# Attention stage of a macaron block: token statistics two batches ahead, token transposes ahead of the routing's

## The diff under test

SyncE loads the rows of batch n+1 in step n, where it loaded those of batch n, ahead of the store of batch n-2. DVE computes the token statistics of batch n+2 at the end of step n, between the routing's statistics and the routing's shift, where it computed those of batch n+1 at the start of step n. PE makes the token transposes of batch n+1 at the end of step n, ahead of the routing's transposes. DVE's loop covers one pair of steps where it covered two; the rest is written out.

```diff
@@ SyncE
             def attention_traffic(n, h, r):
-                load_x1(n, h, r)
+                if r < NBAT - 1:
+                    load_x1(n + 1, h if r % 2 == 0 else h + 1, r + 1)
                 store_x2(n - 2, h - 1, r - 2)
 
-            steps(sp, 2, 2, NBAT, NBAT, attention_traffic)
+            load_x1(2, 1, 2)
+            steps(sp, 2, 2, NBAT - 2, NBAT, attention_traffic)
@@ TensorE
+            def tokens_T(n, h, r):
+                if r >= 2:
+                    pe.wait_ge(s_x2, 2 * (n - 1))
+                for j in range(NJ):
+                    pe.wait_ge(s_axn, NJ * n + j + 1)
+                    for k in range(KD):
+                        mm = nc.tensor.transpose(ps[:, k, j * P:(j + 1) * P],
+                                                 a_xn[:, j, k * P:(k + 1) * P], ident[:, :])
+                mm.then_inc(s_atp, 1)
+
             def attend(n, h, r):
                 early, late, placed = r < NBAT, 1 <= r <= NBAT, r >= 2
                 b, rb = n - 1, r - 1
-                if early:
-                    if r >= 2:
-                        pe.wait_ge(s_x2, 2 * (n - 1))
-                    for j in range(NJ):
-                        pe.wait_ge(s_axn, NJ * n + j + 1)
-                        for k in range(KD):
-                            mm = nc.tensor.transpose(ps[:, k, j * P:(j + 1) * P],
-                                                     a_xn[:, j, k * P:(k + 1) * P], ident[:, :])
-                    mm.then_inc(s_atp, 1)
+                if r == 0:
+                    tokens_T(0, 0, 0)
...
                 if r == NBAT:
                     keep_warm(7, WARM_TAIL[2])
+                if r < NBAT - 1:
+                    tokens_T(n + 1, h if r % 2 == 0 else h + 1, r + 1)
                 if late:
                     if early:
                         pe.wait_ge(s_f, KD * (n + 1))
@@ VectorE
-                if r < NBAT - 1:
-                    norm_stats(n + 1, hn, r + 1)
+                if r == 0:
+                    norm_stats(1, 0, 1)
                 if late:
                     dve.wait_ge(s_kvps, b + 1)
...
                     route_stats(NBAT + b, NBAT // 2 + hb, NBAT + rb)
+                if r < NBAT - 2:
+                    norm_stats(n + 2, h + 1, r + 2)
+                if late:
                     route_shift(NBAT + b, NBAT // 2 + hb, NBAT + rb)
                     route_low(NBAT + b, NBAT // 2 + hb, NBAT + rb)
...
-            steps(dve, 0, 3, NBAT - 1, NBAT + 2, attend)
+            steps(dve, 0, 3, NBAT - 3, NBAT + 2, attend)
```

## The computation

```python
# x: 8 batches of 512 rows, 256 wide; 8 experts, hidden 1024, capacity 640
x = x + 0.5 * ffn(layernorm(x), wg, w1, b1, w2, b2)     # top-1 gate, relu experts
x = x + attn(layernorm(x), Wq, bq, Wk, bk, Wv, bv, Wo, bo, R)
x = x + 0.5 * ffn(layernorm(x), wg, w1, b1, w2, b2)

# attn, 16 heads of 16
q, k, v = split(x @ Wq.T + bq), split(x @ Wk.T + bk), split(x @ Wv.T + bv)
feature(t) = exp(t/4 @ R - 0.5 * sum((t/4)**2))
kv  = feature(k).T @ v                                  # per batch and head
out = feature(q) @ kv / (sum(feature(q)) + 1e-8)
return merge(out) @ Wo.T + bo
# gate: softmax(tokens @ wg), argmax, position by running count, dropped over capacity
```

## The kernel as it stood

| what | value |
| --- | --- |
| time, median of 3 runs | 807.42 us (806.85 to 808.51) |
| the profiled execution | 808.75 us, span 806.7 us |
| PE busy | 719.5 us (89%) |
| PE weight load busy | 554.1 us (69%) |
| DVE busy | 515.6 us (64%) |
| ACT busy | 382.6 us (47%) |
| POOL busy | 271.6 us (34%) |
| chain that ended last | PE 54%, DVE 21%, issue 9%, POOL 6%, ACT 5% |
| token transposes (L911) | first at 327.0, last at 501.7 us |
| mean granted clock of PE | 0.981 of full speed |

### Profiler output for the unedited kernel

One profiled execution on the slowest core, in us unless ns is written; L12 is line 12 of the kernel. 1 busy time (PEld: TensorE's weight loads), 2 busy tenths in 40 slices (PEclk: granted clock), 3 DMA queues, 4 the chain that ended last, 5 costly groups with the idle time before them and its releaser, 6 DMA issues.

```text
span 806.7 us, 15934 instructions
## 1 busy us (share of the span) xinstructions
PE 719.5 (89%) x5903; PEld 554.1 (69%) x5903; DVE 515.6 (64%) x1176; ACT 382.6 (47%) x616; POOL 271.6 (34%) x245
## 2 busy tenths in 40 slices
PE   3457799999999999999999999986999999999993
PEld 3443587787787777577776777753687777778873
DVE  5890467767757762566668676754657766876751
ACT  4740446535733750545464546422734743654550
POOL 3377223442352342101233223224052343344242
PEclk9999799999999999999999999998999999999997
DMA  9982994342332101701220110112132432333000
GB/s 304 328 283 100 321 343 153 108 160 74 123 133 76 40 21 51 253 11 60 73 79 22 46 52 33 54 54 71 62 125 73 144 111 66 130 111 118 7 1 1
DMA packets 63659, 88.24 MB, mean 109 GB/s; under 512 B 5485, under 2 KB 56049, under 8 KB 63416
## 3 DMA queue, kind: packets, MB, share of 16 engines
q1 hardware_dynamic: 56696, 74.05, 28.0%
q0 software_dynamic: 6912, 13.51, 4.9%
HBM read 59.20 MB, written 38.04 MB: 121 GB/s over the span
## 4 chain that ended last, share of the span: by engine, by line
PE 54%; DVE 21%; issue 9%; POOL 6%; ACT 5%; DMA 2%; SPq 1%; DVEq 0%; POOLq 0%; ACTq 0%
PE ps L867 18%; PE ps L881 18%; PE ps L886 9%; PE ps L775 6%; POOL routed L535 3%; DVE w_lo L1182 3%; DVE xs L1167 2%; DVE r_st L1031 2%; DVE arena L1196 1%; ACT r_xn_both L618 1%; DVE rows L1341 1%; DVE a_st L1243 1%; POOL rows L519 1%; ACT r_xn_both L674 1%; DVE r_xT_lo L1048 1%
## 5 line engine op out<-in xcount | busy, mean ns | idle before, releaser
L674 ACT ACTIVATE arena<-ps,b_cols 128x640 f16<-128x640 f32 x128 | 101.7, 794 | 200.2 <-PE ps L867 120.1
L1196 DVE TENSOR_TENSOR arena<-r_xn_both,arena 128x640 f16<-128x640 f32 x128 | 124.0, 983 | 69.6 <-ACT r_xn_both L674 69.6
L867 PE MATMUL ps<-xT_hi,w_hi 128*128 128x320 f16 x512 | 112.1, 301 | 0.0
L867 PE MATMUL ps<-xT_lo,w_hi 128*128 128x320 f16 x512 | 111.9, 300 | 0.0
L867 PE MATMUL ps<-xT_hi,w_lo 128*128 128x320 f16 x512 | 111.5, 299 | 0.0
L674 ACT ACTIVATE r_xn_both<-ps,b_cols 128x640 f32<-128x640 f32 x128 | 101.1, 790 | 0.0
L881 PE MATMUL ps<-w_hi,arena 128*128 128x256 f16 x640 | 83.0, 273 | 15.5 <-DVE w_lo L1182 12.9
L560 POOL DMA_INDIRECT out_dram<-y_rows,y_idx x40 | 41.1, 1029 | 154.0 <-DVE y_rows L1211 130.8
L560 POOL DMA_INDIRECT x_rows<-y_rows,y_idx x40 | 41.0, 1025 | 153.9 <-DVE y_rows L1211 131.2
L550 POOL TENSOR_SCALAR w_hi<-w_sb 128x1024 f16<-128x1024 f32 x32 | 88.6, 2797 | 0.4
L1205 DVE SCALAR_TENSOR_TENSOR y_b<-ps,b_sb 128x256 f32<-128x256 f32 x80 | 34.0, 425 | 78.8 <-PE ps L886 78.8
(11 more groups left out here) (166 smaller groups left out, 1320.8 us busy)
## 6 DMA issues: line engine op xcount, KB each, us to landing
w_sb<-in_L_ffn_w_dram SPq DMA_DIRECT2D x32, 1024.0 KB, 6.2
routed<-filler SPq DMA_DIRECT2D x2, 5200.0 KB, 29.2
xe<-routed SPq DMA_DIRECT2D x14, 650.0 KB, 4.2
rows_first<-in_L_attn_x_dram SPq DMA_DIRECT2D x8, 512.0 KB, 6.9
out_dram<-rows SPq DMA_DIRECT2D x8, 512.0 KB, 3.3
x<-x_rows SPq DMA_DIRECT2D x7, 512.0 KB, 4.4
b_sb<-in_L_ffn_b_dram SPq DMA_DIRECT2D x1, 1024.0 KB
xe<-routed SPq DMA_DIRECT2D x2, 390.0 KB, 3.5
```

The source lines that it names most:

```text
L674: nc.scalar.activation(dst.rearrange("p (a t) -> p a t", a=2), ps[:, b:b + 2, 0:HALF], ACT.Relu, scale=H_SCALE / W_SCALE, bias=b1_cols[:, ...
L867: mm = nc.tensor.matmul(ps[:, b + a, 0:HALF], w_part[:, k, m * P:(m + 1) * P], x_part[:, k, a * HALF:(a + 1) * HALF], start=(k == 0 and i ...
L1196: nc.vector.tensor_tensor(hT_lo[:, m, :], h_full[:, m % 2, :], hT_hi[:, m, :], ALU.subtract).then_inc(s_hlo, 1)
```

## On the chip

The kernel now needs 0.78% less time.

The changed kernel took 801.24 us (median of 4 runs, 799.69 to 801.94) against 807.13 us for the kernel before (4 runs, 806.38 to 808.51): 5.9 us less, a ratio of 0.9922 with a 95% interval of 0.9901 to 0.9944. The forecast was 802.4 us, range 800.6 to 805.4.

The account below looks back on a forecast made before the run. A relay of DVE, POOL, ACT and PE, not one full engine, was taken to bound each batch. Five transitions give 4.75 us, PE's order perhaps 0.3: 807.4 - 5.0 = 802.4 us, range 800.6 to 805.4.

Parts of the forecast that it names:

- The block leaves the path: On DVE, ahead of the kv copy: 1.92 us of token statistics leave the path between batches.
- What the block costs in its new place: On DVE behind the routing aggregation: block fills 1.40 us of idle time and delays shift and routing about 0.6 us.
- What cuts the gain: Before the next projections: gain of 1.3 us cut to about 0.95, because ACT's halves and output products come last.
- PE's new order: On PE: 1.09 us of token transposes go before the routing's; kv products follow at once, ending about 0.2 us earlier.
- The order alone: On PE: the later switch of its order, without moved statistics, may give 0.3 us.
- The load of rows two batches ahead: Load starts after the bias add, 439.3, landing near 443.7 against 444.05 wanted; some transitions may wait a few tenths.
- The way to a slower kernel by a load 1.7 us later than computed: Load beside the routing's scatters stalls DVE before shift; five transitions lose about 0.4 us each: 809.4 us; slower chance 0.06.
- POOL's power beside the block: On POOL: its power may run longer beside the DVE block of statistics; no size given.

## Afterwards

### Why the prediction was right, and which terms were off

The kernel became 5.9 us faster (801.24 against 807.13 us), where 5.0 us had been forecast. The main cause is the one that was named: 1.9 us of token statistics stood on DVE between the routing's low halves and the kv copy, in five transitions between batches, and moved to a place where DVE stood idle. With this part of the change alone, and PE's order as before, the kernel took 801.25 us against 806.71 us for the kernel before, measured beside it. In the profiled executions it gave 5.1 us over the five steps from one batch's residual rows to the next, of 5.95 us with both parts. The step without statistics took 24.45 us before and 24.44 us with this part. Whether the earlier loads or DVE's shorter loop had a share was not tested by itself.

- **The block leaves the path: right.** In the step that is compared in detail (residual rows at 440.89 us before, 436.23 us in the changed kernel) the kv copy (DVE's copy of the kv products out of PSUM) came 11.35 us after the residual rows before and 10.22 us after them now, and the projections behind it 14.54 and 13.30 us. From start to start the block had held the kv copy back by 1.84 us (450.40 to 452.24), where 1.92 us were counted.
- **What the block costs in its new place: too high.** The block was to fill DVE's wait of 1.40 us behind the routing's aggregation and to hold the routing's shift back by 0.6 us. It measured 0.33 us: the shift came 441.11 - 439.38 = 1.73 us after the end of the aggregation. The forecast let the block end at 446.05, 0.08 us more than its own 444.05 + 1.92. The rest is overlap and a slightly shorter block. In the trace the first instruction of the block starts 0.08 us before the aggregation ends (439.30 and 439.38), the shift starts 0.08 us before the block ends (441.11 and 441.19), and the block lasted 1.89 us instead of 1.92. POOL's result was there by then: its power ended at 440.75.
- **What cuts the gain: the releaser partly wrong, and a term missing behind it.** After subtracting 0.6 us the forecast cut the gain from 1.3 to 0.95 us a step, because ACT's halves and the output products would come last. The output products did begin only 0.78 to 0.97 us earlier after the residual rows, 4.35 us over the five steps where 4.75 had been forecast. But ACT's exponentials of the keys, not its halves, held the chain: in the step compared DVE waits 0.35 us for the kv products, and these wait 0.40 us for the exponentials, which ACT does behind the routing's normalisation. That is why the shift still heads the chain in the middle steps: with the statistics put behind the shift it came 1.40 us after the aggregation again, and the second to fourth step fell by another 0.26 to 0.30 us (799.92 us against 806.71). The steps themselves gave 1.04, 1.04, 1.22, 1.44 and 1.21 us, 5.95 us in all. The 1.60 us beyond the output products come between them and the next residual rows, for which the forecast had no term. In the step compared, PE had waited 0.35 us there for the routing's one-hot rows from DVE, and no longer waits.
- **PE's new order: this step failed in part.** The forecast let the kv products follow the routing's transposes at once and end about 0.2 us earlier than before. In the step compared they ended 0.17 us earlier (10.19 against 10.36 us after the residual rows), but not as forecast: they waited 0.40 us for ACT's exponentials. ACT does these behind the routing's normalisation, which the shift releases. Had the shift been held back 0.6 us, as forecast, and not 0.33, the kv products would have ended about 0.1 us later than before (an estimate: 10.19 + 0.27 against 10.36). So the number came out by luck. The order alone was given 0.3 us in the last transition, which gained 0.18 us (24.45 to 24.27). Beside the moved statistics the order gave about 0.8 us over all six steps, by one profiled execution of each kernel; the medians (801.25 us without it, 801.24 with it) do not resolve that. Without the moved statistics the order is a loss, which the forecast did not name: 809.90 us against 806.71. DVE does not follow, and PE's pause before the output products, 0.67 to 1.02 us before, is 1.01 to 1.20 us with it. In two of the five steps PE's granted clock fell to half for 3 to 4 us right behind this pause, and in one of them the 16 output products took 3.76 us instead of 2.12. With most of the pause filled by four products that nothing uses, the clock read 1.00 throughout and the kernel took 808.32 us against 807.15.
- **The load of rows two batches ahead: in time, by little, as computed.** It landed 3.7 to 3.9 us after its issue, where it had taken 4.1 to 4.4 us before, and DVE did not wait in any of the five steps. In the step compared it was issued at 435.00 and so landed about 0.4 to 0.6 us before the statistics began at 439.30. With the DVE part alone one of the five blocks did wait, 0.18 us. The way to a slower kernel by a load 1.7 us later than computed did not come about.
- **POOL's power beside the block: not longer.** The routing's power took 1.01 us beside the statistics, as alone. The tokens' power, on the same shape, took 1.83 and 1.87 us before and 1.83 us after where it ran beside the bias add of DVE, and 1.01 to 1.04 us elsewhere. The Trainium skill, "SBUF — State Buffer", section "Who interferes with whom", says that a DVE instruction with at most one SBUF input, outside the two-port modes, does not contend with GpSimd, and that one with two SBUF inputs contends with a GpSimd instruction that reads SBUF. The traces agree: the statistics read one SBUF tensor and the bias add two.

The total missed by 0.9 us on the good side: in the profiled executions the five transitions gained 1.2 us more than forecast, and the last one 0.1 us less. That it missed by no more owes something to luck, as the kv products, held up by a wait that the forecast had not seen, came out where it had put them.

### What to carry to other kernels

When an in-order engine sits in a relay, look for the work on it that nobody downstream waits for, and for the wait that is nearest in time and about as long; and count from start to start, since neighbouring instructions on DVE overlapped by 0.08 us here: 1.92 us of work in a wait of 1.40 us cost 0.33 us, not 0.52. A later wait, behind the instruction that heads the chain, is better still if nothing needs the result sooner: here it gave another 1.0 us over five steps. Read each half of a two-engine change by itself: here one half carries 5.1 of the 6.1 us, and the other costs 3.2 us when it stands alone. Where a reorder makes PE's pauses longer, as it did here by 0.1 to 0.3 us, read the granted clock before the times.

### What was not expected of the hardware

- With PE's new order alone, PE's granted clock fell from 2.4 to 1.2 GHz after pauses of little more than a microsecond: PE stood idle 1.04 us and 1.20 us before the two slow stretches, both of which came behind the routing's 32 short logit products. In the three other steps of the same run pauses of 1.01 to 1.20 us were followed by no fall, and neither were those of 0.67 to 1.02 us in the kernel before. What decides between them was not settled. The Trainium skill, "TensorE: Matmul & The Clock Gate", section "What's actually happening", says that the throttled state is the default and activity releases it; the runs agree in so far as filling the pause kept the clock at 1.00.
- Eight filler products of 512 columns took 1.89 us where PE had paused for 1.04 us, and held up what stood behind them by 0.63 us. Four took 1.02 us there and held up nothing: the output products began 12.17 us after the residual rows with them as without. Filling a pause pays only while the filling is no longer than the pause.
